# The token product of a vision tower: f32 matmuls replaced by f16 high and low parts, with new engine orders

**Profiler page.** The page is one execution under the profiler, slowest core; times in us unless marked ns, Lnnn a source line. Parts: engine busy times, 40 slices in busy tenths (PEclk is TensorE's granted clock), DMA queues, the critical chain, the costliest instruction groups (busy, mean ns, idle before and its releaser), DMA issues.

```text
span 740.8 us, 25087 instructions; the slowest of 8 cores (737.1 to 740.8 us)
## 1 busy us (share of the span) xinstructions
PE 694.0 (94%) x9824; PEld 587.8 (79%) x9824; DVE 562.3 (76%) x1484; ACT 543.3 (73%) x1621; POOL 416.7 (56%) x546
## 2 busy tenths in 40 slices
PE   7268799999999999999999999999999999999976
PEld 6256578888978888888978888888978788887865
DVE  4886487969788786969788787969688787777652
ACT  0497877777878787777878787777878787875533
POOL 4153474755557484755556483856556483838451
PEclk9777899999999999999999999999999999999989
DMA  7911010101001010101001010101010000000000
GB/s 238 287 39 34 1 36 3 35 11 35 10 7 39 3 44 2 35 11 36 10 15 31 3 44 2 36 11 35 12 31 15 2 10 3 10 2 10 3 10 10
DMA packets 11197, 22.44 MB, mean 30 GB/s; under 512 B 2460, under 2 KB 6392, under 8 KB 10824
## 3 DMA queue, kind: packets, MB, share of 16 engines
q1 hardware_dynamic: 11080, 20.82, 9.3%
HBM read 18.40 MB, written 2.42 MB: 28 GB/s over the span
## 4 chain that ended last, share of the span: by engine, by line
PE 83%; DVE 5%; ACT 5%; DMA 2%; POOL 2%; issue 1%; SPq 1%; POOLq 0%; DVEq 0%; ACTq 0%
PE banks L696 81%; DMA pT<-in_wk 2%; PE banks L742 2%; ACT p L1059 1%; DVE wqk_mean L1201 1%; DVE nmax L1264 1%; DVE nmax L1362 1%; SPq L557 1%; PE banks L926 1%; POOL oT L687 1%; POOL qkn L668 1%; POOL sq L662 0%; ACT parts L1015 0%; DVE rsumT L1385 0%; DVE pT L1205 0%
## 5 line engine op out<-in xcount | busy, mean ns | idle before, releaser
L1059 ACT ACTIVATE p<-banks,nmax 99x197 f32<-99x197 f32 x384 | 158.6, 438 | 18.6 <-DVE nmax L1264 18.2
L1264 DVE TENSOR_REDUCE nmax<-banks 99x4 f32<-99x788 f32 x96 | 91.9, 974 | 74.1 <-PE banks L696 73.8
L668 POOL TENSOR_TENSOR qkn<-qkn,ln_b 128x396 f32<-128x396 f32 x96 | 80.5, 852 | 106.3 <-DVE qkn L1356 106.3
L696 PE MATMUL banks<-qkb 64*99 64x197 f16 x2304 | 129.2, 249 | 2.4 <-POOL qkb L673 1.2
L696 PEld LDWEIGHTS banks<-qkb 64*99 64x99 f16 x2304 | 107.1, 123 | 12.0 <-issue 6.1
L673 POOL TENSOR_TENSOR qkb<-qkn,qkb 128x396 f16<-128x396 f32 x96 | 89.2, 937 | 36.5 <-ACT qkb L1079 36.4
L696 PE MATMUL banks<-x2T,wqkc 128*128 128x198 f16 (+1 forms) x960 | 91.7, 251 | 1.9 <-DVE x2T L1299 1.9
L1362 DVE TENSOR_REDUCE nmax<-banks 99x4 f32<-99x788 f32 x96 | 89.0, 971 | 0.9 <-PE banks L696 0.9
L696 PEld LDWEIGHTS banks<-x2T,wqkc 128*128 128x128 f16 (+1 forms) x960 | 82.2, 98 | 6.6 <-issue 2.2
L1117 ACT ACTIVATE pT<-banks 99x788 f32<-99x788 f32 x96 | 71.1, 838 | 20.8 <-PE banks L696 20.5
L1059 ACT ACTIVATION_READ_ACCUMULATOR p<-banks,nmax 99x1 f32 x384 | 84.3, 220 | 0.0
(11 more groups left out here) (160 smaller groups left out, 1469.1 us busy)
## 6 DMA issues: line engine op xcount, KB each, us to landing
xa<-in_xa SPq DMA_DIRECT2D x16, 300.1 KB
xb<-in_xb SPq DMA_DIRECT2D x16, 300.1 KB
out_tokens<-res SPq DMA_DIRECT2D x16, 74.2 KB
out_tokens<-res SPq DMA_DIRECT2D x16, 73.5 KB
pT<-in_wq SPq DMA_DIRECT2D x1, 1152.0 KB, 12.1
pT<-in_wk SPq DMA_DIRECT2D x1, 1152.0 KB, 16.5
on<-in_sel_max SPq DMA_DIRECT2D x1, 594.0 KB
oS<-in_wq SPq DMA_DIRECT2D x1, 576.0 KB
```

Of the source, the lines that this page charges most:

```text
L668: nc.gpsimd.tensor_tensor(normed, normed, ln_b[:].unsqueeze(2).to_broadcast([128, 2, TP]), op=ALU.add).then_inc(s_qkb.up(), 1)
L696: return nc.tensor.matmul(o, l, r, start=first, stop=last)
L1059: last = nc.scalar.activation(p1[0:TC, h, c, :], o[0:TC, j, c * T:c * T + T], ACT.Exp, bias=nmax1[:, c, h:h + 1], accum_out=sum1[:, c, h:h ...
L1264: V.tensor_reduce(nmax1[:, :, 2 * n:2 * n + 2].rearrange("p c h -> p h c"), pair(img, "s1", n)[0:TC, :, 0:2 * T].rearrange("p h (c q) -> p ...
```

**Old kernel.**

- median of 3 runs: 744.41 us (741.84 to 820.95)
- profiled execution: 742.57 us, span 740.8 us (cores 737.1 to 740.8)
- TensorE matmul busy: 694.0 us, 94%
- VectorE, ScalarE, GpSimd busy: 562.3 us (76%), 543.3 us (73%), 416.7 us (56%)
- TensorE idle before the x1T transposes: 14.1 us in 3 waits, all for GpSimd's low parts
- granted TensorE clock, 0 to 20, 20 to 40, 40 to 60, 60 to 100 us: 1.00, 0.66, 0.75, 0.87 of full speed

**Reference program.**

```python
def _L0_tok_ref(x, freq_weight_h, freq_weight_w, proj_w, proj_b, cls_token, pos_emb):
    patches = ...                                   # 196 patches of 16x16, 3 channels
    x_fft = jnp.fft.rfft2(patches, norm='ortho').real
    x_fft = x_fft * freq_weight_h[...] * freq_weight_w[...]
    x_proj = jnp.einsum('bnf,ef->bne', x_fft.transpose(...).reshape(B, N, C * P * PW), proj_w) + proj_b
    return jnp.concatenate([cls, x_proj], axis=1) + pos_emb
h = _L0_tok_ref(x, ...)                             # 197 tokens of 192
h = h + _L0_attn_ref(_layernorm(h, axis=-1), ...)   # 12 heads of 16
h = h + _L0_ffn_ref(_layernorm(h, axis=-1), ...)    # gated attention, 12 heads of 64
return h
```

**Change tried.** The folded rows are cut into three chunks of 128 and a tail of 6. ScalarE makes the f16 high part of `xs` (`xh`, 128x594 and 128x198), GpSimd the low part (`xl`, 128x792), and the weight is split once at the start. TensorE takes per half of the tokens 6 matmuls on the high part, 3 on the low part and one on the tail, which holds its three products in 18 rows and zeros below: 20 f16 matmuls per image. The two input halves arrive by one DMA for the 128-row chunks and one of 18 rows for the tail. `basis` and `proj_tok` are staged in the tile `p1`. All four engine lists are new; per image they hold the old phases with `xh` and `xl` added, in other places and with other banks.

```diff
-KC, KR = 4, 98
+KC, KR = 4, 128
+TAIL = 6
...
-tok@0 x1T@1 qk1@0 qk1@7 s1@56 s1@34 v1@2 tok@1 qk1@0 s1@56 s1@12 s1@34 s1@56 x1T@7 ctx@0 qk1@7 qk1@1 ctx@2 ctx@3 s1@45 s1@67
+tok@0 x1T@1 qk1@0 qk1@7 v1@6 s1@45 s1@23 qk1@1 tok@0 s1@67 s1@45 x1T@0 s1@12 s1@67 ctx@3 qk1@0 qk1@4 ctx@5 ctx@1 v1@2 s1@67
...
     "dve": """
-fold prep tok prep prep prep x1T prep prep qk1 prep fold s1 s1 qk1 tok s1 qk1 s1 ctx s1 s1 ctx x1T ctx qk1 cl cl cl fold s1
+fold prep prep prep tok prep prep prep x1T fold prep qk1 qk1 s1 s1 s1 tok qk1 s1 ctx s1 x1T fold s1 ctx ctx cl qk1 qk1 cl cl
...
     "act": """
-prep nx1 prep x1T qk1 prep qk1 prep prep prep s1 v1 s1 qk1 s1 nx1 s1 x1T s1 s1 qk1 ctx ctx ctx qk1 s1 v1 s1 nx2 qk1 s1 x2T
+xh prep prep nx1 prep x1T prep prep qk1 xh qk1 prep v1 s1 s1 qk1 s1 nx1 s1 x1T s1 ctx s1 qk1 xh qk1 ctx ctx v1 s1 s1 qk1 nx2
...
+            sp.wait_ge(s_idle, 2)
             load(0)
...
+            def x_low(img, _):
+
+                pool.wait_ge(*s_xh.at(img, 1))
+                nc.gpsimd.tensor_tensor(xp[:, 1], xs[:], xp[:, 0], op=ALU.subtract).then_inc(s_xl.up(), 1)
...
-                pe.wait_ge(*s_fold.at(img, 1))
-                for c in range(2):
-                    for k in range(KC):
-                        last = mm(o[0:TC, c * D:c * D + D], xs[:, k, c * TC:c * TC + TC], weff[:, k, :], k == 0, k == KC - 1)
+                pe.wait_ge(*s_xh.at(img, 1))
+                for c in range(2):
+                    for w in range(2):
+                        for k in range(3):
+                            mm(o[0:TC, c * D:c * D + D], xp[:, 0, k, c * TC:c * TC + TC], weff[:, w, k, :], w + k == 0, False)
+                    if c == 0:
+                        pe.wait_ge(*s_xl.at(img, 1))
+                    for k in range(3):
+                        mm(o[0:TC, c * D:c * D + D], xp[:, 1, k, c * TC:c * TC + TC], weff[:, 0, k, :], False, False)
+                    last = mm(o[0:TC, c * D:c * D + D], xp[:, 1, 3, c * TC:c * TC + TC], weff[:, 1, 3, :], False, True)
...
+            for k in range(KC):
+                act.wait_ge(s_weff, 2 * len([block for block in BASIS_BLOCKS if block[0] <= k]))
+                nc.scalar.activation(weff[:, 0, k, :], banks[:, k, 0:D], ACT.Copy,
+                                     scale=W_SCALE if k < 3 else tail_rows[:, 1:2]).then_inc(s_weff_high, 1)
+
+            def x_high(img, _):
+
+                act.wait_ge(*s_fold.at(img, 1))
+                if img > 0:
+                    act.wait_ge(*made(img - 1, "tok", 0))
+                nc.scalar.activation(xp[:, 0, 0:3], xs[:, 0:3], ACT.Copy)
+                nc.scalar.activation(xp[:, 0, 3], xs[:, 3], ACT.Copy, scale=tail_rows[:, 0:1]).then_inc(s_xh.up(), 1)
...
-            dve.wait_ge(s_weff, 2 * len(BASIS_BLOCKS))
             for k in range(KC):
-                last = V.tensor_copy(weff[:, k, :], banks[0:KR, k, 0:D])
+                dve.wait_ge(s_weff_high, k + 1)
+                last = V.scalar_tensor_tensor(weff[:, 1, k, :], banks[:, k, 0:D], W_SCALE, weff[:, 0, k, :], ALU.mult, ALU.subtract)
...
-                V.tensor_tensor(xs[:, :, 1:T], xa[:], xb[:], op=ALU.add).then_inc(s_fold.up(), 1)
+                dve.wait_ge(*s_xl.at(img, 0))
+                V.tensor_tensor(xs[:, :, 1:T], xab[:, 0], xab[:, 1], op=ALU.add).then_inc(s_fold.up(), 1)
```

More of the change, by code:

```diff
@@ L57, with chunk_rows @@
 FOLDED = PATCH * PATCH // 2 + 2
-BASIS_BLOCKS = [(k, c) for k in range(KC) for c in range(CH) if c * FOLDED < (k + 1) * KR and (c + 1) * FOLDED > k * KR]
+ROWS = CH * FOLDED
+assert ROWS == 3 * KR + TAIL
+def chunk_rows(k):
+    return range(k * KR, (k + 1) * KR) if k < 3 else [3 * KR + i % TAIL for i in range(3 * TAIL)]
+BASIS_BLOCKS = [(k, c) for k in range(KC) for c in range(CH) if any(row // FOLDED == c for row in chunk_rows(k))]
 def fold_pairs():
@@ L85, in fold_basis @@
     cos[:, first == mirror] /= 2
+    flat = np.zeros((PATCH * PW, CH, ROWS), np.float32)
+    for c in range(CH):
+        flat[:, c, c * n:(c + 1) * n] = cos
     out = np.zeros((PATCH * PW, CH, KC * KR), np.float32)
-    for c in range(CH):
-        out[:, c, c * n:(c + 1) * n] = cos
+    for k in range(KC):
+        rows = list(chunk_rows(k))
+        out[:, :, k * KR:k * KR + len(rows)] = flat[:, :, rows]
     halves = out.reshape(2, 72, CH, KC, KR).transpose(1, 0, 2, 3, 4)
@@ L133, in shape_constants @@
     c["basis"] = fold_basis()
+    tail = np.zeros((128, 2), np.float32)
+    tail[0:TAIL, 0] = 1.0
+    tail[2 * TAIL:3 * TAIL, 1] = W_SCALE
+    c["tail_rows"] = tail
     return c
@@ L161 @@
[L161 to L165, removed]
@@ new lines @@
+s2@01 qk@6 qk@7 qk@4 nmT@5 qk@6 st@01 st@23 st@45 st@67 st@01 st@23 gT@4 x1T@5 sm@6 s1@01 s1@23 ms@7 sm sm ms ms ctx@5 o2@0
+o2@1 qk1@6 gb@7 gb@4 qk1@3 rstd@7 rstd@2 gb@0 o2@1 ctx@7 ctx@4 v1@5 rstd@6 s1@01 s1@23 v2@7 wo@4 rstd@5 v2@6 qk1@7 rstd@4
+tok@6 s1@01 rstd@5 v2@2 v2@3 proj@4 x2T@5 s2@67 s2@01 qk@2 s2@45 s2@67 s1@01 qk@2 s2@34 s2@56 qk@7 qk@2 qk@7 nmT@3 qk@4
+st@56 st@01 st@23 st@45 st@67 st@01 gT@2 x1T@3 sm@4 s1@56 s1@01 ms@7 sm sm ms ms ctx@3 o2@5 o2@6 qk1@4 gb@2 gb@0 qk1@1
+rstd@2 rstd@5 gb@7 o2@6 ctx@0 ctx@2 v1@3 rstd@1 s1@45 s1@67 v2@0 wo@2 rstd@3 v2@1 qk1@0 rstd@2 tok@1 s1@67 rstd@5 v2@4 v2@3
@@ new lines @@
+ctx@1 o2@6 o2@7 qk1@0 gb@2 gb@3 qk1@4 rstd@2 rstd@5 gb@6 o2@7 ctx@3 ctx@2 v1@7 rstd@1 s1@56 s1@34 v2@0 wo@2 rstd@7 v2@1
+qk1@0 rstd@2 tok@1 s1@67 rstd@5 v2@4 v2@3 proj@2 x2T@1 s2@67 s2@45 qk@0 s2@12 s2@67 s1@45 qk@0 s2@12 s2@67 qk@3 qk@0 qk@1
+nmT@2 qk@3 st@67 st@45 st@01 st@23 st@67 st@45 gT@0 x1T@1 sm@2 s1@67 s1@34 ms@5 sm sm ms ms ctx@1 o2@6 o2@7 qk1@0 gb@2 gb@3
+qk1@4 rstd@2 rstd@5 gb@6 o2@7 ctx@3 ctx@2 v1@7 rstd@1 s1@56 s1@34 v2@0 wo@2 rstd@7 v2@1 qk1@0 rstd@2 tok@1 s1@67 rstd@5 v2@4
+v2@3 proj@2 x2T@1 s2@67 s2@45 qk@0 s2@12 s2@67 s1@45 qk@0 s2@12 s2@67 qk@3 qk@0 qk@1 nmT@2 qk@3 st@67 st@45 st@01 st@23
@@ new lines @@
+st@01 st@23 gT@7 sm@6 s1@45 s1@01 ms@2 sm sm ms ms ctx@3 o2@4 o2@5 gb@6 gb@7 rstd@4 rstd@2 gb@0 o2@1 ctx@5 ctx@6 rstd@7 v2@4
+wo@3 rstd@2 v2@1 rstd@0 rstd@7 v2@6 v2@1 proj@5 x2T@0 s2@67 s2@23 qk@0 s2@45 s2@67 qk@3 s2@45 s2@67 qk@0 qk@1 qk@0 nmT@7
+qk@6 st@45 st@23 st@01 st@67 st@45 st@23 gT@0 sm@1 ms@7 sm sm ms ms o2@6 o2@5 gb@4 gb@3 rstd@2 rstd@1 gb@0 o2@7 rstd@6 v2@5
+rstd@7 v2@4 rstd@6 rstd@3 v2@2 v2@7 proj@1 s2@45 s2@23 s2@01 s2@56 s2@34 s2@01 nmT@7 st@01 st@23 st@45 st@67 st@01 st@23
+gT@4 sm@5 sm sm o2@6 o2@7 gb@0 gb@1 gb@2 o2@3 proj@7
@@ L222 @@
-s1 wo qk1 rstd rstd s1 s2 proj qk1 x2T s2 s2 s2 s1 s2 s2 nm gl nmT ctx gate gate gate s1 s1 ctx gs var ctx rstd rstd on rstd
-rstd cl on cl cl on wo rstd rstd s2 proj x2T s2 s2 s2 s2 s2 nm gl nmT gate gate gate gs var rstd rstd on rstd rstd on on
-rstd rstd s2 proj s2 s2 s2 s2 s2 nm gl nmT gate gate gate gs on on on proj
+fold prep prep prep tok prep prep prep x1T fold prep qk1 qk1 s1 s1 s1 tok qk1 s1 ctx s1 x1T fold s1 ctx ctx cl qk1 qk1 cl cl
+s1 s1 wo s1 tok qk1 x2T s1 ctx s1 x1T fold s1 ctx var ctx rstd cl qk1 rstd qk1 cl cl rstd s1 s1 wo rstd rstd s1 rstd tok qk1
@@ new lines @@
+x2T s2 s2 s2 s2 s1 s2 s2 nm gl nmT ctx gate gate gate s1 x1T fold s1 ctx gs var on ctx on rstd cl qk1 rstd on qk1 cl cl rstd
+s1 s1 wo rstd rstd s1 rstd tok qk1 proj x2T s2 s2 s2 s2 s1 s2 s2 nm gl nmT ctx gate gate gate s1 x1T fold s1 ctx gs var on
+ctx on rstd cl qk1 rstd on qk1 cl cl rstd s1 s1 wo rstd rstd s1 rstd tok qk1 proj x2T s2 s2 s2 s2 s1 s2 s2 nm gl nmT ctx
+gate gate gate s1 x1T fold s1 ctx gs var on ctx on rstd cl qk1 rstd on qk1 cl cl rstd s1 s1 wo rstd rstd s1 rstd tok qk1
+proj x2T s2 s2 s2 s2 s1 s2 s2 nm gl nmT ctx gate gate gate s1 x1T fold s1 ctx gs var on ctx on rstd cl qk1 rstd on qk1 cl cl
@@ new lines @@
+rstd s1 s1 wo rstd rstd s1 rstd tok qk1 proj x2T s2 s2 s2 s2 s1 s2 s2 nm gl nmT ctx gate gate gate s1 x1T fold s1 ctx gs var
+on ctx on rstd cl qk1 rstd on qk1 cl cl rstd s1 s1 wo rstd rstd s1 rstd tok qk1 proj x2T s2 s2 s2 s2 s1 s2 s2 nm gl nmT ctx
+gate gate gate s1 x1T fold s1 ctx gs var on ctx on rstd cl qk1 rstd on qk1 cl cl rstd s1 s1 wo rstd rstd s1 rstd tok qk1
+proj x2T s2 s2 s2 s2 s1 s2 s2 nm gl nmT ctx gate gate gate s1 x1T fold s1 ctx gs var on ctx on rstd cl qk1 rstd on qk1 cl cl
+rstd s1 s1 wo rstd rstd s1 rstd tok qk1 proj x2T s2 s2 s2 s2 s1 s2 s2 nm gl nmT ctx gate gate gate s1 x1T fold s1 ctx gs var
@@ new lines @@
+gate gate gate s1 x1T fold s1 ctx gs var on ctx on rstd cl qk1 rstd on qk1 cl cl rstd s1 s1 wo rstd rstd s1 rstd tok qk1
+proj x2T s2 s2 s2 s2 s1 s2 s2 nm gl nmT ctx gate gate gate s1 x1T s1 ctx gs var on ctx on rstd cl qk1 rstd on qk1 cl cl rstd
+s1 s1 wo rstd rstd s1 rstd qk1 proj x2T s2 s2 s2 s2 s1 s2 s2 nm gl nmT ctx gate gate gate s1 s1 ctx gs var on ctx on rstd cl
+rstd on cl cl rstd wo rstd rstd rstd proj x2T s2 s2 s2 s2 s2 s2 nm gl nmT gate gate gate gs var on on rstd rstd on rstd rstd
@@ new lines @@
+bl h1b nx2l bias bl bias bl root1 bl bl sq nx1l sq mgx h2b sq sq sq sq ol ol bias bias xl bl ol bias root2 bias bl h1b nx2l
```

(22 more changed lines are left out.)

179 lines of the change are left out of this document (74 added, 105 removed).

**Predicted.** The prediction took TensorE alone to bound the kernel between 100 and 600 us. It summed 742.5 - 17 (cheaper token product) + 2 (longer start) to about 728 us, with a range of 721 to 737 us.

**After the run.** New time over old: 0.993, so faster.

The changed kernel takes 738.64 us, the median of 8 runs (736.85 to 805.14), beside 743.73 us for the kernel before (8 runs, 741.84 to 820.95). The ratio is 0.993, with a 95% interval of 0.9916 to 0.9945: faster by 0.7%, some 5 us, and less than the forecast of 728 us with 737 us as its upper bound. The medians count every run, the ratio only undisturbed ones. The profiled execution took 739.81 us, with a span of 738.0 us on core 7, the slowest; the other cores ended at 732.4 to 735.0.

A forecast was written before the change was run, and what follows sets the result against it.

The forecast's parts named there:

- TensorE is the bound in the steady stretch: Between 100 and 600 us TensorE alone bounds the kernel, busy 498.67 of 500 us, so removed work shortens every image.
- The product costs 1.76 instead of 2.83 us: Token product on TensorE: 20 f16 matmuls at 88 ns, 1.76 us per image, replace the f32 product's 2.83 us.
- The other engines have room, and the new orders have nothing to win in the steady stretch: Steady stretch: about 1 us per image added on ScalarE, 1.9 on GpSimd, both under 85%; almost no wait left to win.
- The period of 38 us: Time per image against which ScalarE and GpSimd, with the added work, were said to stay under 85%.
- 1.07 us less per image, about 17 us in all: Token product on TensorE: the f16 matmuls save 1.07 us per image, about 17 us over 16 images.
- I count 2 us lost: Start: first layer-1 matmuls come perhaps 5 us later behind VectorE's weight preparation, part of it hidden; 2 us lost.
- slower case: Late product chain makes TensorE wait over 1 us per image and the start loses 5 us, giving 748 us.

**Why the prediction was wrong.**

The kernel went from 743.73 to 738.64 us, a gain of 5 us where 15 to 16 were forecast. **The main cause: the cheaper token product pays only where TensorE sets the pace, and four of the 16 products lie ahead of that, in a start that got 5 us longer.** From the first output (the last product of the output projection of an image) to the twelfth the median core went from 455.91 to 445.92 us, 10.0 us for 11 products. The products of the first five images are all done before the first output, which came at 153.55 instead of 148.51 us.

**TensorE is the bound in the steady stretch: right.** On core 2, between 200 and 530 us it is busy for 330.00 of 330.00 us in both kernels.

**The product costs 1.76 instead of 2.83 us: right.** One period shows 2.84 us before and 1.81 after, 90.5 ns for each of the 20 matmuls. The Trainium skill ("TensorE: Matmul & The Clock Gate", section "Wait — 56ns, not 53.3ns?") puts back-to-back warm matmuls N / 2.4 GHz plus about 2.5 ns apart, which gives an estimate of 82.5 ns at 192 columns; the trace, where each matmul has a weight load of its own, is 8 ns above it. The period fell by 0.91 us (41.45 to 40.54, an eleventh of those stretches).

**The other engines have room, and the new orders have nothing to win in the steady stretch: half right.** With the f32 product in the new lists the 11 periods take 456.37 us, as before, so the lists alone win nothing. But with the f16 product in the old lists, the two new operations inserted, TensorE waits 0.76 us per image for a scale from VectorE, the periods take 454.25 us and the kernel 745.87 us. Room in busy time is not room in the order. The sizes were close: the high part takes 1.1 us of ScalarE (1 was forecast) and the low part 1.7 us of GpSimd (1.9), and the two are busy for 82% and 63% of the 11 periods. The period of 38 us to which the forecast compared them stands in no row; it was 41.45 us, and 40.54 after.

**"1.07 us less per image, about 17 us in all": this step is wrong.** It multiplied a saving read between 100 and 600 us by all 16 images. Those 17.1 us are 10.0 us in the 11 periods, 1.8 us by which the periods shrank less than the forecast saving (11 x 0.16), and 5.3 us for the first five images (5 x 1.07). As a whole this last part bought nothing. With only the product put back to f32 in the new lists, the first output came at 151.31 us; with f16 at 153.55. Counted from the first reduction over the qk weights, the first three copies of the transposed tokens (x1T) come at the same time with either product (15.2, 36.8 and 64.1 or 64.2 us): three savings gone in waits. The stretch to the fourth copy is 2.4 us longer with the cheaper product, 38.9 against 36.5. Only the fifth product, in the last stretch before the first output, where TensorE is never idle, pays: 23.40 against 24.35 us. The cheaper product thus pays 0.95 us each in 12 of 16 images, 11.4 us, and loses 2.4 of them in the start. TensorE's time in the start, from the first reduction over the qk weights to the first output, splits into work at full speed, idle time, and time lost to half clock (each 2 us slice's busy time times what the clock lacked), mean of 8 cores:

```
                                     work   idle   half clock   sum
kernel before                        88.9   23.6      10.0     122.5
new lists, f32 product               89.1   28.1       7.8     125.0
new lists, f16 product (the change)  83.6   32.9      10.1     126.6
... and the first layer norm early   83.6   28.6      13.2     125.4
... and products on zeros in waits   96.7*  22.0       8.2     126.9
(* includes the added products)
```

The f16 product took 5.5 us of work out, 4.8 us came back as idle time and 2.3 as half clock. TensorE waits there for chains through the other engines, and a shorter product only makes it wait longer. In the stretch that got 2.4 us longer the parts are 1.1 us less work, 1.8 us more idle time and 1.7 us of half clock that the kernel with the f32 product does not have there. Of the idle time 0.9 us is a longer wait for the second layer's transposed tokens (x2T, 2.49 against 1.55 us).

**"I count 2 us lost" in the start: too small, with the mechanism seen.** The first positions-add did move behind the qk weights, 24.5 to 32.0 us, and the first x1T came 7.0 us later. The first output came 5.0 us later. Of that the new lists alone, with the f32 product, account for 2.8, near the 2 that were counted, and the f16 product in them for 2.2 where the sum had 5.3 of gain. The 5 us are what the forecast had in its slower case; the wait per image that it joined to them did not come, as TensorE waits for nothing from 200 to 530 us. Counted from the first reduction, which leaves out that the weights themselves landed 0.8 us later, the two are 2.5 and 1.6. Putting the first layer norm back in front of the weights took the kernel to 735.2 us and won 6.7 us at the first x1T but 1.1 at the first output; the old order at the head of both VectorE's and ScalarE's list won 1.7 there (736.7 us), and the second image's parts earlier as well 2.0 (734.4 us). Each removal uncovered the next wait: the maxima, the second image's low parts, ScalarE's `v`. By their ratios to the kernel before (0.9891, 0.9908 and 0.9894 against 0.993) the repairs were worth 2.9, 1.6 and 2.7 us.

**The clock has a part, of 1.7 us.** In the changed kernel TensorE's clock is at its lower level for 3.4 us near 110 us on all eight cores; with the f32 product in the same lists it is not there on any. With 26 products on zeros put ahead of that place the fall stayed on five cores and was gone on three: the five took 40.91 us from the third to the fourth copy of x1T, the three 39.25, or 1.66 us less. In the first 100 us it is different: more products on zeros in the waits, beside the early first layer norm, brought the clock there from 0.76 to 0.85 on one core, and the first output came no earlier and the kernel took longer (738.4 against 735.2 us). Part of that is the added products' own time, so this run only shows that the clock was not worth paying for there. The Trainium skill's picture (same page, section "HAM oscillation — how this bites in real kernels") has waits that let the clock fall and so cost time in the next burst of matmuls; the fall behind the wait of 2.49 us agrees with it.

**Left open.** Even with the start repaired, its first output stays 3 us later than before the change, though with less work on TensorE. Against the kernel before, the stretch from the first to the second copy of x1T is 2.3 us longer there (26.5 against 24.2) and that from the third to the fourth 1.4 (38.9 against 37.5), and the one between them 1.4 shorter (27.2 against 28.6). Which entries of the lists hold that was not settled. Nor was it settled whether the fall of the clock near 110 us follows from the longer wait ahead of it: the products meant to fill that wait could only start at its end.

The measured parts add up: 743.7 - 10.0 for the periods - 0.6 at the end + 5 in the start gives 738.

**What to carry to other kernels.**

Count a saving per item only over the items whose period the saved engine sets: cut the span at events (the load that lands, the first output, the nth output, the end) and multiply by the periods in between, not by the number of items. In a start that waits on other engines, work taken off TensorE turned into idle time here, and a moved wait is worth only what stands before the next wait behind it. A new operation on an engine with spare busy time may still delay a small result that the bounding engine needs, so its place in the list decides.

**What the runs showed of the hardware that was not expected.**

**VectorE and GpSimd hold each other up, in both directions.** On core 2 of the changed kernel the second subtraction of VectorE over the qk weights ran from 36.27 to 38.83 us, and GpSimd's subtraction of the low parts, issued at 36.67, took 3.01 us instead of its median of 1.00:

```profile
L656 POOL TENSOR_TENSOR parts<-xn,parts x32: 988/1001/3016, 41.9 to 676.0; 99x384 f16<-99x384 f32 x32
```

That is core 7's list of the line: shortest, median and longest ns. Less 2.16 us in which both ran it is 0.85 us, near its normal length, as if GpSimd had stood still. All eight cores have it (3.01 to 3.02 us), and where it starts ahead of VectorE's subtraction, as on core 2 with the early first layer norm (at 30.14 against 31.20 us), it takes 1.00. The other way round, on core 2 near 110 us, two tiny operations of VectorE end just as an operation of GpSimd ends:

```profile
109.67 1.05 DVE L1281 TENSOR_SCALAR negmean<-both 99x2 f32<-99x2 f32 x1
109.75 0.94 POOL L700 TENSOR_TENSOR qkb<-qkn,qkb 128x396 f16<-128x396 f32 x1
...
110.63 1.78 DVE L1282 TENSOR_SCALAR vare<-both 99x2 f32<-99x2 f32 x1
110.65 0.84 POOL L695 TENSOR_TENSOR qkn<-qkn,ln_b 128x396 f32<-128x396 f32 x1
...
111.45 0.93 POOL L700 TENSOR_TENSOR qkb<-qkn,qkb 128x396 f16<-128x396 f32 x1
```

The second takes 1.78 us where its median is 0.16, and x2T, which stands behind it in VectorE's list, was copied at 112.81. With the f32 product the same two took 0.30 and 0.89 us, and TensorE's wait for x2T was 1.55 instead of 2.49 us. The Trainium skill ("SBUF — State Buffer", section "SBUF: two separate sides") describes an exclusive lock on a port pair that the two engines share, held for a whole instruction, for VectorE operations with two SBUF inputs or in a two-port mode. The 128x2304 subtraction with its two inputs agrees with that, 3.01 us against 1.00; the 99x2 operations read one tile, and the trace does not show their mode.

**A fall of TensorE's clock costs its full price where TensorE sets the pace.** Besides the 1.66 us near 110 us, the last four images show it: in the changed kernel five cores took 130.7 us for them, with 1.7 us of TensorE's work lost to the lower level, and three took 132.1 to 132.3 us, with 3.2 to 3.4 us lost and the same 7.0 us of idle time.

**One late load moves a core's whole end.** The qk weights (1152 KB) landed between 25.4 and 31.6 us on the eight cores of one execution. From the reduction over them to the end, the changed kernel took 706.4 to 707.5 us on every core, so the core with the load at 31.6 us ended at 738.0 and the others at 732.4 to 735.0. Its load took 19.0 us from issue to landing, that of another core 15.2, and it was issued at 12.6 us, where the others issued theirs between 10.6 and 12.2. So the slowest core's time has some us in it that depend on the loads and not on the work.
